# A scratch in HBM reordered so that the tiles of one part are neighbours in memory

### What is the reference?

```python
e = jnp.stack([tbl_f[ids[:, f]] for f in range(39)], axis=1)      # (1024, 39, 16)
x0 = xk = e
for idx, (W, b) in enumerate([(w0, b0), (w1, b1), (w2, b2)]):     # W: (39, k, 128)
    z = relu(jnp.einsum('bhd,bkd,hks->bsd', x0, xk, W) + b[None, :, None])
    if idx != 2:
        xk = z[:, :64, :]                # the lower half goes to the next layer
        direct.append(z[:, 64:, :])
    else:
        direct.append(z)
logit = jnp.sum(jnp.concatenate(direct, axis=1), axis=-1)         # (1024, 256)
h = jnp.concatenate([logit, dense_ctx], axis=1)
h = relu(h @ W_top1 + b_top1)
h = relu(h @ W_top2 + b_top2)
y = h @ W_top3
```

### What was edited?

The scratch is laid out as [step][row][512 columns] and not as [row][all columns]. The gathered fields are put in the order 0, 2, 4, ..., 38, 1, 3, ..., 37, and the weights of layer 0 are permuted on the host to match it, so that the rows of equal parity of a part are neighbours in memory: a load of a part is one run of n times 2 KB to every partition, where it was n runs of 2 KB each. A store of a chunk is split in four, one for each step. The loads of `x_shift` and `x_rep` still take runs of 2 KB, from rows 2 KB apart.

```diff
-    x0_dram = nc.dram_tensor("x0_scratch", [X0_ROWS, PITCH], FP32).ap()
+    x0_dram = nc.dram_tensor("x0_scratch", [STEPS, X0_ROWS, N], FP32).ap()
...
+FIELDS = tuple(range(0, F, 2)) + tuple(range(1, F, 2))
...
     def stored(c):
-        return 16 * (len(FIRST_PIECES) + len(PIECES) * c)
+        return 16 * QS * (len(FIRST_PIECES) + len(PIECES) * c)
+    def row_at(s, row):
+        return (s * X0_ROWS + row) * N
 
     def load_rows(eng, i, part, j, p0, p1):
         a, b = PARTS[part]
         n = len(range(a, min(b, LAST)))
-        eng.dma_start(x0_pair[p0:p1, i % 2, a:a + n, :],
-                      bass.AP(x0_dram.tensor, (2 * a + j) * PITCH + i * N, [[0, p1 - p0], [2 * PITCH, n], [1, N]])
+        eng.dma_start(x0_pair[p0:p1, i % 2, a:a + n, :].rearrange("p t n -> p (t n)"),
+                      bass.AP(x0_dram.tensor, row_at(i, a + j * TILES), [[0, p1 - p0], [1, n * N]])
                       ).then_inc(s_pair[i % 2][part], 16)
...
             def store(c, piece):
                 f0, f1, at = piece
-                sp.dma_start(bass.AP(x0_dram.tensor, (at + f0) * PITCH + c * CHUNK * D, [[D, CHUNK], [PITCH, f1 - f0], [1, D]]),
-                             e[:, f0:f1, :]).then_inc(s_st, 16)
+                for q in range(QS):
+                    sp.dma_start(bass.AP(x0_dram.tensor, row_at(c * QS + q, at + f0), [[D, SB], [N, f1 - f0], [1, D]]),
+                                 e[q * SB:(q + 1) * SB, f0:f1, :]).then_inc(s_st, 16)
...
                     sp.dma_start(shift[rows, 0:tiles, :],
-                                 bass.AP(x0_dram.tensor, j * PITCH + s * N, [[PITCH, F], [SLOTS * PITCH, tiles], [1, N]])
+                                 bass.AP(x0_dram.tensor, row_at(s, j), [[N, F], [SLOTS * N, tiles], [1, N]])
                                  ).then_inc(shifts_landed(s)[0], 16)
-                    sp.dma_start(repeated[rows, :], bass.AP(x0_dram.tensor, s * N, [[PITCH, F], [1, N]])
+                    sp.dma_start(repeated[rows, :], bass.AP(x0_dram.tensor, row_at(s, 0), [[N, F], [1, N]])
                                  ).then_inc(shifts_landed(s)[0], 16)
...
-                    pool.indirect_dma_start(emb[:, c % 2, f * D:(f + 1) * D], None, tables[f][:, :],
-                                            bass.IndirectOffsetOnAxis(ap=ids_all[:, c, f:f + 1], axis=0)).then_inc(landed, 16)
+                    pool.indirect_dma_start(emb[:, c % 2, f * D:(f + 1) * D], None, tables[FIELDS[f]][:, :],
+                                            bass.IndirectOffsetOnAxis(ap=ids_all[:, c, FIELDS[f]:FIELDS[f] + 1], axis=0)).then_inc(landed, 16)
...
-    w0 = np.asarray(L0_rec_w0)
+    w0 = np.asarray(L0_rec_w0)[np.ix_(FIELDS, FIELDS)]
```

More of the change, by code:

```diff
@@ L19 @@
 QS = STEPS // CHUNKS
-COLS = B * D
-PITCH = COLS + 256
+FIELDS = tuple(range(0, F, 2)) + tuple(range(1, F, 2))
 SHIFTS = (F + 1) // 2
@@ L224, in load_last @@
         eng.dma_start(x0_pair[0:HALF, i % 2, LAST, :],
-                      bass.AP(x0_dram.tensor, 2 * LAST * PITCH + i * N, [[0, HALF], [1, N]])
+                      bass.AP(x0_dram.tensor, row_at(i, LAST), [[0, HALF], [1, N]])
                       ).then_inc(s_pair[i % 2][part], 16)
```

### Where does the old version spend its time?

The page is one execution under the profiler, slowest core; times in us unless marked ns, Lnnn a source line. Parts: engine busy times, 40 slices in busy tenths (PEclk is TensorE's granted clock), DMA queues, the critical chain, the costliest instruction groups (busy, mean ns, idle before and its releaser), DMA issues.

```text
span 1323.5 us, 11443 instructions
## 1 busy us (share of the span) xinstructions
PE 1195.3 (90%) x3832; PEld 731.3 (55%) x3832; DVE 1102.6 (83%) x745; ACT 544.1 (41%) x575; POOL 849.7 (64%) x504
## 2 busy tenths in 40 slices
PE   0056769999999999999999999999999999999978
PEld 0023336666556666556666665566665666666546
DVE  3036468998999999999999999989999999999972
ACT  0022124444444444444444444444444444444434
POOL 6775457776777788777777777778875544552210
PEclk9988879999999999999999999999999999999989
DMA  5399498999999999999999999999999999896210
GB/s 111 51 218 189 78 198 176 194 185 210 192 199 199 209 202 200 202 205 221 198 194 186 206 202 193 194 209 201 198 203 209 208 200 199 188 197 167 51 43 1
DMA packets 204383, 234.44 MB, mean 177 GB/s; under 512 B 83298, under 2 KB 95443, under 8 KB 204324
## 3 DMA queue, kind: packets, MB, share of 16 engines
q1 hardware_dynamic: 147780, 151.41, 55.5%
q10 hardware_dynamic: 46560, 79.72, 27.4%
q0 software_dynamic: 9984, 2.58, 2.0%
HBM read 229.83 MB, written 3.81 MB: 177 GB/s over the span
## 4 chain that ended last, share of the span: by engine, by line
PE 80%; POOL 7%; DVE 4%; DMA 4%; issue 4%; SPq 0%; ACT 0%; DVEq 0%; POOLq 0%; ACTq 0%
PE z_ps L434 30%; PE z_ps L386 14%; PE z_ps L410 8%; PE z_ps L398 7%; PE z_ps L399 7%; POOL emb L341 6%; PE z_ps L426 4%; PE z_ps L418 4%; PE z_ps L419 4%; DMA x_pair<-x_scratch 2%; DVE s_low L720 2%; DMA x_rep<-x_scratch 1%; DVE prod_ps L695 1%; PE z_ps L409 1%; DVE prod L709 1%
## 5 line engine op out<-in xcount | busy, mean ns | idle before, releaser
L356 POOL TENSOR_TENSOR plow<-prod,p_high 128x1024 fp32r<-128x1024 f32 x128 | 304.7, 2386 | 328.0 <-ACT p_high L545 326.6
L709 DVE TENSOR_TENSOR prod<-x_pair,x_dup 128x2048 f32<-128x2048 f32 x192 | 438.3, 2283 | 30.2 <-DMA x_pair<-x_scratch 28.4
L434 PE MATMUL z_ps<-prod,w 128*128 128x512 f32 x1024 | 463.1, 595 | 0.0
L536 ACT CAST s_high<-prod_ps 128x1536 fp32r<-128x1536 f32 (+1 forms) x192 | 249.5, 1300 | 474.4 <-DVE prod_ps L695 316.8
L341 POOL DMA_INDIRECT emb<-tbl,ids_all x312 | 304.4, 976 | 80.7 <-issue 73.9
L695 DVE TENSOR_TENSOR prod_ps<-x_pair,x_dup 128x1536 f32<-128x1536 f32 (+1 forms) x192 | 304.2, 1584 | 42.6 <-ACT x_dup L565 17.7
L720 DVE TENSOR_TENSOR s_low<-prod_ps,s_high 128x1536 fp32r<-128x1536 f32 (+1 forms) x192 | 268.2, 1397 | 48.4 <-ACT s_high L536 48.2
L434 PEld LDWEIGHTS z_ps<-prod,w 128*128 128x128 f32 x1024 | 195.4, 191 | 195.9 <-issue 185.7
L386 PE MATMUL z_ps<-x_shift,w 117*128 117x512 f32 x434 | 201.8, 606 | 88.5 <-DVE x_shift L744 77.6
L349 POOL TENSOR_TENSOR x_shift<-x_shift,x_rep 117x2048 f32<-117x2048 f32 (+1 forms) x60 | 241.7, 4034 | 12.1 <-DMA x_rep<-x_scratch 11.6
L398 PE MATMUL z_ps<-s_high,w_hi 128*128 128x512 f32 x448 | 215.9, 482 | 20.7 <-ACT s_high L536 14.5
(11 more groups left out here) (67 smaller groups left out, 549.3 us busy)
## 6 DMA issues: line engine op xcount, KB each, us to landing
x_pair<-x_scratch SPq DMA_DIRECT2D x96, 512.0 KB, 11.0
x_pair<-x_scratch ACTq DMA_DIRECT2D x192, 256.0 KB, 9.9
x_shift<-x_scratch SPq DMA_DIRECT2D x62, 546.0 KB
x_pair<-x_scratch SPq DMA_DIRECT2D x64, 384.0 KB, 7.9
x_pair<-x_scratch ACTq DMA_DIRECT2D x128, 192.0 KB, 9.3
x_shift<-x_scratch SPq DMA_DIRECT2D x31, 468.0 KB
x_pair<-x_scratch SPq DMA_DIRECT2D x64, 128.0 KB, 9.9
x_rep<-x_scratch SPq DMA_DIRECT2D x93, 78.0 KB
```

The lines of the kernel that those rows point to most:

```text
L356: nc.gpsimd.tensor_tensor(plow[:, at:at + 2, :], prod[:, at:at + 2, :], p_high[:, 2 * j:2 * j + 2, :].bitcast(FP32), ALU.subtract).then_in ...
L434: last = nc.tensor.matmul(z_ps[l][:, :], w_32[:, plain_at(l, t), :], prod[:, U_SLOT[k] + t - a, :], start=False, stop=False)
L536: nc.scalar.copy(s_high[:, g % 2, 0:b - a, :], prod_ps[:, 0:b - a, :]).then_inc(s_hs, 1)
L709: nc.vector.tensor_tensor(prod[:, at:at + b - a, :], x0_pair[:, s % 2, a:b, :], x_in(l, s)[:, :].unsqueeze(1).to_broadcast([S, b - a, N]), ...
```

### How fast was the old version?

| | before |
|---|---|
| median of three executions, us | 1321.18 (1320.83 to 1323.89) |
| the profiled execution: its own time, its span, us | 1325.34, 1323.5 |
| TensorE matmul busy, us (share of the span) | 1195.3 (90%) |
| VectorE busy | 1102.6 (83%) |
| GpSimd busy | 849.7 (64%) |
| ScalarE busy | 544.1 (41%) |
| mean granted clock of TensorE, share of full speed | 0.981 |
| HBM read, written, MB | 229.83, 3.81 |
| packets of all DMA queues | 204383 |
| of them under 512 B, under 2 KB, under 8 KB | 83298, 95443, 204324 |

### What was expected?

TensorE was taken to set the pace once steps run evenly, so only the start could shorten: 3 to 5 us off 35 us of transfer waits, stores fitting in slack. 1321.2 - 4 gave about 1317 us, range 1307 to 1325 us.

### Did it help?

About level: a run takes 0.38% more time than it did.

| | before | after |
|---|---|---|
| median, us (20 executions each) | 1320.3 | 1324.31 |
| range, us | 1315.35 to 1323.89 | 1321.36 to 1334.75 |
| profiled execution, us | 1325.34 | 1329.79 |

The ratio is 1.0038 with a 95% interval of 1.0023 to 1.0052: the change makes the kernel slower by some 4 to 5 us (the medians differ by 4.0 us, the ratio stands for 5.0). Both profiled executions lie 5 us above the median of their kernel, so what one trace shows has to be read with a few microseconds of scatter in mind.

What follows compares the result with a forecast made beforehand.

Steps and rivals of the forecast that it cites:

- TensorE sets the pace in the steady part: From 600 to 1000 us TensorE is busy for 400.00 of 400 us; cheaper loads there only widen others' slack.
- a run of 8 KB is moved in 10 to 15% less time than four of 2 KB: Loads from the scratch: estimated saving of 10 to 15% per 8 KB run, from the packet cost of 64-byte stores.
- 3 to 5 us come off the two transfers from the scratch that the start waits for: Start, after about 112 us: waits for x_pair (15.72 us) and x_rep (19.77 us), some 35 us, shorten by 3 to 5.
- part of x_rep's wait stays because its runs stay 2 KB long: Start, x_rep's 19.77 us transfer: part of the wait is for runs staying 2 KB long, and latency; no size given.
- the fourfold store issues fit into SyncE's slack: Second chunk's stores: 24 issues for six, which ended at 143 us, 19 us before SyncE's next; a few us more fit.
- The strongest way to end slower: Each chunk: store issues delay SyncE's loads, or long broadcast runs move no faster; 0.7 us a chunk, 1327 us; slower chance 0.13.

### Why was the prediction wrong?

The main cause is double: the long runs on ScalarE's queue, and the four store issues in place of one. Of a loss of 0.38% (ratio 1.0038; medians 1324.31 and 1320.3 us), giving ScalarE's loads their 2 KB runs back alone leaves 0.14%, making the stores in 8 issues a chunk in place of 24 alone leaves 0.12%, and both together leave nothing: 1319.55 us, ratio 0.9994 (0.9981 to 1.0007). Each is worth 0.18 to 0.26%, about 3 us, whether the other is there or not. With some 0.14% either way on each ratio, a single one of these differences is hardly clear of noise; the mean of the two for either cost is (0.21% and 0.23%, each within 0.14%), and which of them is larger is not settled.

- **That TensorE sets the pace in the steady part, and cheaper loads bring nothing there: right.** From 600 to 1000 us it was busy for 399.98 of 400 us, before 400.00.
- **That a run of 8 KB is moved in 10 to 15% less time than four of 2 KB: wrong in size.** On ScalarE's queue it was 3% (565 ns against 4 x 146 ns; the queue's time went from 5,802 to 5,609 us), on SyncE's nothing. The size was an estimate from 64-byte stores, whose packets take 11 ns in the mean. The gain depends on the other queue: where only SyncE's loads were long, its 8 KB runs took 466 ns in place of 536, and its queue's time fell by 5%. Not even that made the kernel faster (1322.52 us, ratio 1.0014).
- **That 3 to 5 us come off the two transfers from the scratch that the start waits for: wrong in sign.** The first went from 15.72 to 14.56 us, the second, x_rep, from 19.77 to 22.86 us, together 1.9 us longer. This is the step that failed. It costed a transfer by its own runs, and left out who shares the engines with it. With 2 KB runs on both queues SyncE's had 47% and ScalarE's 50% of the engines' time from 82 to 109 us; with ScalarE's runs at 6 to 8 KB it was 34% to 61%. x_shift and x_rep, for which GpSimd and then TensorE wait, are in SyncE's queue and kept their 2 KB runs. With all of SyncE's loads short and ScalarE's long the kernel took 1331.1 us (ratio 1.0073); with ScalarE's loads short and SyncE's x_pair loads long, 1322.52 us (1.0014).
- **That part of x_rep's wait stays because its runs stay 2 KB long: true, and it was the hint.** The transfer kept its form and still took 3.1 us more in the one pair of traces. In the eight traces it took over 22 us only in the two with ScalarE's runs long and 24 store issues, and 18.4 to 19.8 us in the other six.
- **That the fourfold store issues fit into SyncE's slack: right in the stretch looked at, wrong for the kernel.** In the second chunk the issues ended at 150 us and SyncE's next came at 162 us. But the split put into the kernel before by itself cost 0.22% (1323.56 us, interval 0.06 to 0.39%). In the steady part the stores of a chunk stand between loads, and all issues from the first store to the last took 23.2 us where they took 21.6, with the split alone 23.9. The store issues themselves went from about 4 to 18 to 22 us, but the six x_pair issues between them from about 18 to 3.4.
- **The strongest way to end slower named the store issues, or long runs that move no faster, at 0.7 us a chunk and 1327 us: half of the cause.** It had the stores right in kind, but gave an end slower by over 0.3% a chance of 0.13. That one queue's long runs cost the other it did not have. The median of 1324.31 us lies inside the range of 1307 to 1325 us by the width of the range and not by its argument, which was for a gain of 4 us.

Settled is that both costs are real and that together they are the whole loss. Not settled is by which wait the stores cost theirs: ScalarE's wait for the stores was 8.9 us in the changed kernel and 7.9 us with 8 issues, which was nonetheless faster by 0.26%. Nor is it settled how the long runs cost theirs. The shift of shares is seen from 82 to 109 us. While x_rep's transfer ran there was none: ScalarE's queue had 41.1% of the engines' time before (164 to 184 us) and 40.7% after (164 to 188 us). Yet in the one pair of traces 3.3 of the 5 us arise between 151 and 209 us, around this transfer; and in a profiled execution with long runs and 8 store issues it took 18.91 us. That the shares are the way from ScalarE's long runs to the lost time is argued and not shown.

### What carries over to other kernels?

Before making some loads' runs longer, look at what shares the DMA engines with them: here the queue whose runs had grown more took a larger share while both were at work (61% for 50%), and the kernel, which waited for the other queue's 2 KB loads, got slower. Where runs are 2 KB already there is little to win (3% here, and 5% at most). If only one queue's runs can grow, this case is for the queue of the urgent loads: 1.0014 that way and 1.0073 the other way. It is no gain either, since 2 KB runs on both gave 1.0011. A layout that makes a store into four has to be charged with the issues, and the charge is read from all issues of the queue over that stretch: the store issues alone took five times as long, all issues together 8% longer.

### What was not expected of the hardware?

- Runs of 8 KB in place of 2 KB saved ScalarE's queue 3% of the engines' time for the same bytes: 146 ns for 2 KB, 423 ns for 6 KB, 565 ns for 8 KB. On SyncE's queue a run of 8 KB took 536 ns with ScalarE's runs long too, and 466 ns with ScalarE's at 2 KB.
- The same stores took 3.6 to 4.5 us of issue time a chunk in six issues, 7.5 to 12.6 us in eight and 16.3 to 23.0 us in 24, in the steady part. What they took more, the loads issued between them took less, so the time of one kind of issue alone is no measure of its cost: all issues of the stretch took 21.6 us in the kernel before and 20.5 to 23.9 us in the others.
- Most of the difference between the traces lies in the start. In the eight traces, one of each kernel, GpSimd's multiplication for step 3 began between 177 us (span 1317.9 us) and 188 us (span 1328.0 us), while the time from there to the end lay between 1139 and 1145 us.
